# Attention heads in pairs, with the products regrouped to 512 moving columns

**Profiler page.** One profiled execution on the slowest core, in us unless ns is written; L12 is line 12 of the kernel. 1 busy time (PEld: TensorE's weight loads), 2 busy tenths in 40 slices (PEclk: granted clock), 3 DMA queues, 4 the chain that ended last, 5 costly groups with the idle time before them and its releaser, 6 DMA issues.

```text
span 421.0 us, 7537 instructions; the slowest of 8 cores (419.4 to 421.0 us)
## 1 busy us (share of the span) xinstructions
PE 407.0 (97%) x3010; PEld 388.1 (92%) x3010; DVE 307.3 (73%) x520; ACT 180.5 (43%) x325; POOL 125.3 (30%) x102
## 2 busy tenths in 40 slices
PE   6996999999999999999999999999999999999994
PEld 6996989999899998999899998999989998999783
DVE  1688687677856887487875878668884878658895
ACT  3631595116831277303851158312673038610752
POOL 2986382102701054100711018010450007200380
PEclk9998799999999999999999999999999999999998
DMA  7922311100000001000000000110000100000000
GB/s 188 294 69 68 90 44 26 26 0 2 19 9 27 2 0 26 0 26 2 0 26 27 0 2 0 26 26 0 2 26 1 26 2 0 2 2 0 2 0 25
DMA packets 6497, 11.74 MB, mean 28 GB/s; under 512 B 704, under 2 KB 1216, under 8 KB 6464
## 3 DMA queue, kind: packets, MB, share of 16 engines
q1 hardware_dynamic: 6464, 11.28, 9.5%
HBM read 11.01 MB, written 0.26 MB: 27 GB/s over the span
## 4 chain that ended last, share of the span: by engine, by line
PE 86%; DVE 6%; DMA 3%; POOL 2%; issue 1%; ACT 1%; SPq 0%; DVEq 0%
PE ring L436 21%; PE ring L437 21%; PE ring L438 21%; PE ot_acc L436 7%; PE ot_acc L438 7%; PE ot_acc L437 7%; DMA scores<-operands 2%; DVE running_max L592 2%; PE ring L488 2%; POOL wk_split L346 2%; DVE scores L589 1%; DMA raw<-operands 1%; DVE vv L573 1%; ACT vv L396 1%; PE shift_row L495 0%
## 5 line engine op out<-in xcount | busy, mean ns | idle before, releaser
L396 ACT ACTIVATE kt<-ring 128x512 fp32r<-128x512 f32 x64 | 38.0, 596 | 119.7 <-PE ring L438 119.7
L436 PE MATMUL ring<-xt,wk_split 128*128 128x256 f32 x256 | 75.1, 293 | 2.2 <-POOL wk_split L346 1.1
L436 PE MATMUL ot_acc<-pt,vv 128*128 128x256 f32 x256 | 73.8, 288 | 0.2
L437 PE MATMUL ring<-xt,wk_split 128*128 128x256 f32 x256 | 73.4, 287 | 0.0
L438 PE MATMUL ring<-xt,wk_split 128*128 128x256 f32 x256 | 73.3, 286 | 0.0
L436 PE MATMUL ring<-qt,kt 128*128 128x256 f32 x256 | 72.8, 285 | 0.0
L437 PE MATMUL ring<-qt,kt 128*128 128x256 f32 x256 | 72.4, 283 | 0.0
L438 PE MATMUL ring<-qt,kt 128*128 128x256 f32 x256 | 72.4, 283 | 0.0
L438 PE MATMUL ot_acc<-pt,vv 128*128 128x256 f32 x256 | 72.4, 283 | 0.0
L437 PE MATMUL ot_acc<-pt,vv 128*128 128x256 f32 x256 | 72.4, 283 | 0.0
L628 DVE TENSOR_TENSOR pt<-scores,pt 128x512 fp32r<-128x512 f32 x64 | 49.4, 776 | 22.5 <-ACT pt L407 22.5
(11 more groups left out here) (92 smaller groups left out, 847.8 us busy)
## 6 DMA issues: line engine op xcount, KB each, us to landing
raw<-operands SPq DMA_DIRECT2D x25, 256.0 KB, 2.7
scores<-operands SPq DMA_DIRECT2D x8, 256.0 KB, 7.2
bias<-adj SPq DMA_DIRECT2D x8, 256.0 KB, 9.0
y<-x_res SPq DMA_DIRECT2D x1, 256.0 KB, 3.2
out<-y SPq DMA_DIRECT2D x2, 128.0 KB, 2.0
```

The costliest lines, as they stand in the source:

```text
L396: nc.scalar.activation(dst[0], src, ACT.Copy, scale=factor).then_inc(hi_ready, 1)
L436: nc.tensor.matmul(dst, lhs(1), rhs(0), start=first, stop=False)
L437: nc.tensor.matmul(dst, lhs(0), rhs(1), start=False, stop=False)
```

**Starting point.**

| | before |
|---|---|
| time, median of 3 runs | 421.53 us (421.43 to 422.23) |
| span of the profiled execution, slowest core | 421.0 us (cores: 419.4 to 421.0) |
| TensorE matmul busy | 407.0 us (97%), 3010 instructions |
| VectorE busy | 307.3 us (73%), 520 |
| ScalarE busy | 180.5 us (43%), 325 |
| GpSimd busy | 125.3 us (30%), 102 |
| TensorE's share of the chain that ended last | 86% |

**Task.**

```python
q = (x @ Wq).reshape(h, n, d)        # x 2048x256, Wq 256x2048; h = 8, n = 2048, d = 256
k = (x @ Wk).reshape(h, n, d)
v = (x @ Wv).reshape(h, n, d)
a = jnp.einsum('hnd,hmd->hnm', q, k) * d ** -0.5
a = a + adj + adj
a = jnp.where(adj == 0.0, -1000000.0, a)
a = jax.nn.softmax(a, axis=-1)
a = jnp.where(adj == 0.0, 0.0, a)
out = jnp.einsum('hnm,hmd->hnd', a, v).transpose(1, 0, 2).reshape(n, h * d)
x = layernorm(x + out @ Wout, eps=1e-05)
```

**Change tried.** Two heads are worked at a time. q of both heads is one matmul chain of 512 columns (2 x 256 queries). The keys are no longer projected: q is multiplied by a column block of Wk (item g), and the result by x (item s), which gives the scores. The values are no longer projected either: the probabilities are multiplied by x (item t) and the result by Wv (item o). All four have 512 moving columns; only the output product (out) and the transposes are narrower. A pair is worked in four steps of two key blocks; the softmax of a pair's four steps runs while g and s of the next pair are computed. Sums and maxima are taken over 1024 elements at a time and folded once per pair. x is also loaded untransposed (xr), and the order of the loads is new.

The core of the diff (the lines taken out are those of the functions printed above):

```diff
+PAIR = 2
+PAIRS = HEADS // PAIR
+GROUPS = BLOCKS // 2
+STEPS = PAIRS * GROUPS
+CHUNKS = GROUPS * KC
+SLOTS = CHUNKS * PAIR
...
+def scores_of(s):
+    items = []
+    for kt in range(KC):
+        items += [("s", s, kt, h) for h in range(PAIR)]
+        if s % GROUPS or kt:
+            items.append(("peak", s, kt))
+    return items
+def probabilities(s):
+    a = [[("cut", s, c), ("exp", s, c)] for c in range(4)]
+    b = [[("hi", s, c), ("lo", s, c)] for c in range(4)]
+    return [a[0] + a[1] + b[0], a[2] + b[1], a[3] + b[2], b[3]]
...
 def schedule():
+    items = prologue()
+    for s in range(GROUPS, STEPS + GROUPS):
+        p, u = divmod(s, GROUPS)
+        t, late = s - GROUPS, s >= STEPS
+        own = p - 1
+        soft = probabilities(t)
+        if u == 0:
+            if not late:
+                items += [("q", p, 0)]
+                if p == 1:
+                    items += [("top", 0)]
+                    items += [("q", p, 1), ("shift", 0)]
+                else:
+                    items += [("shift", own)]
+                    items += [("out", own - 1, 0, i) for i in range(TILES)]
+                    if ("wout", 2 * own - 1) in LOADS and 2 * own - 1 < WQ_HOME_FROM:
+                        items += splits(("wout", 2 * own - 1))
+                    items += [("q", p, 1)]
+            else:
+                items += [("shift", own)]
+                items += [("out", own - 1, h, i) for i in range(TILES) for h in range(PAIR)]
+                items += splits(("wout", 2 * own), ("wout", 2 * own + 1))
+            items += soft[0] + soft[1]
+            g = groups_of(s) if not late else []
+            for n in range(len(g)):
+                items += [g[n]] + (soft[n + 2] if n < 2 else [])
+            if late:
+                items += soft[2] + soft[3]
+            if not late and p >= 2:
+                items += [("out", own - 1, 1, i) for i in range(TILES)]
+        elif not late:
+            g = groups_of(s)
+            items += [g[0]] + soft[2] + [g[1]] + soft[3] + g[2:]
+        if s < STEPS - 1:
+            items += transfers(t, 0) + transfers(t, 1)
+            if u == GROUPS - 1:
+                items += [("sumfold", own), ("sums", own)]
+                items += splits(("xr", 2 * p), ("xr", 2 * p + 1))
+            items += sums_of(t) if u < GROUPS - 1 else []
+            items += scores_of(s)
+        elif s == STEPS - 1:
+            items += transfers(t, 0)
+            items += scores_of(s)
+            items += transfers(t, 1) + [("sumfold", own), ("sums", own)]
+            items += splits(("xr", 2 * p), ("xr", 2 * p + 1))
+        else:
+            items += [("t", t, h, dc) for dc in range(KC) for h in range(PAIR)]
+        o = [("o", t, dc, m) for dc in range(KC) for m in range(KC)]
+        after = probabilities(t + 1) if u < GROUPS - 1 else [[], [], [], []]
+        if u == GROUPS - 1 and not late:
+            if p + 1 < PAIRS:
+                items += splits(("xt", 2 * p + 2), ("xt", 2 * p + 3))
+            items += [("fold", p)] + o[:3] + [("ot", own, 0), ("top", p), o[3], ("ot", own, 1)]
+        elif not late:
+            items += after[0] + o[:2] + after[1] + o[2:]
+            if u == 1:
+                if p == 1:
+                    items += splits(("wout", 0))
+                else:
+                    items += splits(("wout", 2 * own))
+                    if p == PAIRS - 1:
+                        items += splits(("wout", 2 * own + 1))
+        elif u < GROUPS - 1:
+            items += after[0] + o[:1] + after[1] + o[1:2] + after[2] + o[2:3] + after[3] + o[3:]
+        else:
+            items += [("sumfold", own), ("sums", own)]
+            items += o[:3] + [("ot", own, 0), o[3], ("ot", own, 1)]
+            items += [("out", own, h, i) for i in range(TILES) for h in range(PAIR)]
+        if late and u < GROUPS - 1:
+            items += sums_of(t)
+    return items
...
+        xt = sb("xt", [P, 2, KC, PAIR * ROWS], F32R)
+        xr = sb("xr", [P, 2, PAIR, KC, HIDDEN], F32R)
+        qt = sb("qt", [P, 2, KC, BANK], F32R)
+        gt = sb("gt", [P, 2, KC, 2, BANK], F32R)
+        tt = sb("tt", [P, 2, KC, 2, BANK], F32R)
+        pt = sb("pt", [P, 4, 2, BANK], F32R)
+        raw = sb("raw", [P, 2, BANK])
+        scores = sb("scores", [P, SLOTS, BANK])
...
+            def query(x):
+                p, m = x[1:]
+                if m == 0:
+                    wait_for_split(pe, LOAD_NO["wq", 0])
+                    wait_for_split(pe, LOAD_NO["xt", PAIR * p])
+                    wait_for_split(pe, LOAD_NO["xt", PAIR * p + 1])
+                for kc in range(KC):
+                    last = product(bank_of(x), lambda part: wq_split[:, part, kc, m * P:(m + 1) * P],
+                                   lambda part: xt[:, part, kc, :], kc == 0, kc == KC - 1)
                 return last
+            def group(x):
+                s, b, ec = x[1:]
+                p, u = divmod(s, GROUPS)
+                if b == ec == 0:
+                    pe.wait_ge(bank_free, BANK_NO["q", p, 1] + 1)
+                col = (2 * u + b) * HIDDEN + ec * P
+                if p == 0 and ec == 0:
+                    wait_for_split(pe, LOAD_NO["wk", 2 * u + b])
                 for kc in range(KC):
+                    last = product(bank_of(x), lambda part: wk_split[:, part, kc, col:col + P],
+                                   lambda part: qt[:, part, kc, :], kc == 0, kc == KC - 1)
                 return last
+            def score(x):
+                s, kt, h = x[1:]
+                if kt == h == 0:
+                    pe.wait_ge(bank_free, BANK_NO["g", s, 1, 1] + 1)
+                keys = slice(h * ROWS + kt * P, h * ROWS + (kt + 1) * P)
+                cols = slice(h * ROWS, (h + 1) * ROWS)
+                for ec in range(KC):
+                    last = product(two(bank_of(x)), lambda part: xt[:, part, ec, keys],
+                                   lambda part: group_tile(s)[:, part, ec, :, cols], ec == 0, ec == KC - 1)
                 return last
+            def transfer(x):
+                s, h, dc = x[1:]
+                if s % GROUPS == 0 and dc == 0:
+                    wait_for_split(pe, LOAD_NO["xr", s // GROUPS * PAIR + h])
+                for kt in range(KC):
+                    if dc == 0:
+                        pe.wait_ge(pt_ready, 4 * s + h * KC + kt + 1)
+                    last = product(bank_of(x), lambda part: xr[:, part, h, kt, dc * P:(dc + 1) * P],
+                                   lambda part: pt[:, h * KC + kt, part, :], kt == 0, kt == KC - 1)
+                return last
+            def weigh(x):
+                s, dc, m = x[1:]
+                p, u = divmod(s, GROUPS)
+                if m == 0:
+                    pe.wait_ge(bank_free, max(BANK_NO["t", s, h, dc] for h in range(PAIR)) + 1)
+                if p and u == 0 and dc == 0:
+                    pe.wait_ge(ot_ready, (p - 1) * KC + m + 1)
+                for b in range(2):
+                    if p == 0 and dc == 0 and m == 0:
+                        wait_for_split(pe, LOAD_NO["wv", 2 * u + b])
+                    col = (2 * u + b) * HIDDEN + m * P
+                    last = product(ot_acc[:, m, :], lambda part: wv_split[:, part, dc, col:col + P],
+                                   lambda part: tt[:, part, dc, b, :], u == dc == b == 0,
+                                   u == GROUPS - 1 and dc == b == 1)
+                if u == GROUPS - 1 and dc == 1:
+                    last.then_inc(ot_full, 1)
...
+            def queries_first(x, tile):
+                for h in range(PAIR):
+                    for i in range(TILES):
+                        n = h * TILES + i
+                        last = nc.tensor.transpose(bank_of(x)[:, n * P:(n + 1) * P],
+                                                   tile[:, h, 0, i * P:(i + 1) * P], ident[:, :])
                 return last
+            def shift(p):
+                pe.wait_ge(top_ready, p + 1)
+                for h in range(PAIR):
+                    for i in range(TILES):
+                        n = h * TILES + i
+                        last = nc.tensor.transpose(shift_row[:, n * P:(n + 1) * P],
+                                                   running_max[:, h, 0, i * P:(i + 1) * P], ident[:, :])
                 last.then_inc(shift_full, 1)
...
+            def bias_scores(x):
+                s, kt, h = x[1:]
+                k, n = s % GROUPS * KC + kt, slot(s, kt, h)
+                if s < GROUPS and h == 0:
+                    dve.wait_ge(bias_ready, k + 1)
+                if s < GROUPS and ("slot", n) in HOMES:
+                    wait_for_split(dve, max(m for m, home in enumerate(HOMES) if home == ("slot", n)))
+                if s >= GROUPS:
+                    dve.wait_ge(pool_summed, SUM_NO["sum", s - GROUPS, kt if s % GROUPS else 1] + 1)
+                dve.wait_ge(bank_full, BANK_NO[x] + 1)
```

(182 more changed lines are left out.)

471 lines of the change are left out of this document (157 added, 314 removed).

**Forecast.** TensorE was taken to bound the kernel: 421.5 us, minus 15 for merged matmuls, minus 3 for fewer transposes, plus 3.5 for waiting in the last pair and the tail, gives 407 us, range 400 to 415.

**Effect.** The edit cost 15.8% of the run time.

The changed kernel takes 489.52 us (median of 4, 488.7 to 498.66) against 421.88 us: the ratio is 1.158 (95% interval 1.1545 to 1.1617). It is 16% slower where 3% faster was forecast. In some executions part of the cores show a lower granted clock and take some per cent longer; the ratios leave those executions out, and the last two experiments are judged by their other cores.

The account below looks back on a forecast made before the run.

Parts of the forecast that it names:

- The saving of the wide matmuls: TensorE's stream: 1200 pairs of narrow matmuls merged, minus 15 us; transposes fall from 80 to 48, minus 3 us.
- Its demand of 35 in 48 us becomes about 35 in 46, which still fits: VectorE beside TensorE's stream: same elements in as many 512-wide operations, 0.776 us for the dearest, so no time added.
- The last pair: End of the kernel: softmax no longer hidden by value steps, 2 us of waiting, and 1 to 2 us more in the tail.
- The clock: Granted clock, 1.00 from 108 to 156 us before: no term in the sum, a drop named only for the slower outcome.
- its case for the other side: Four pair boundaries: softmax waits of about 5 us each, clock pulled down, over 18 us, giving 424 us; chance of slower 0.06.

Follow-up runs that it names:

- the last two experiments: Two edits of the changed kernel: TensorE's wait for p taken away, 478.65 us; each GpSimd sum done as two of 512 elements, 487.98 us.

**Why the prediction was wrong.**

The forecast was 407 us (400 to 415); the changed kernel took 489.5 us against 421.9 before. The step that failed is the one that took VectorE's work over from the kernel before, and with it the price of the last pair.

**Main cause.** The softmax of a pair reaches TensorE late, for two reasons that act on the same operation, the low part of p on VectorE. First, GpSimd's sums of the exponentials, now 1024 elements wide and released by the fourth exponential of each step, run just when that operation is due, and its mean length goes from 776 to 1468 ns (VectorE's busy time for the 64 of them from 49.4 to 93.7 us). Second, the new list hands each chunk of scores from VectorE to ScalarE to VectorE with nothing in between, so VectorE stands idle 59.0 us ahead of those operations (22.5 before). With the sums held back until the low parts are made, the kernel took 438.6 us; with only the softmax items put in another order (the next chunk's exponential and high part ahead of this chunk's low part), 444.9 us; with both, 421.9 us. These two account for 67.6 of the 82.5 us by which the forecast missed. TensorE's waits fell with them from 64.5 to 21.3 us, and its mean granted clock rose from 0.931 to 0.985.

**The saving of the wide matmuls: right.** The forecast was that one matmul of 512 columns every 0.2275 us replaces two of 256 at 0.120 us each, and transposes fall from 80 to 48: 18 us less. Measured, they start 0.227 us apart, and a pair's stream, worked out from that, adds up to 93.9 us against the 98.8 us that two heads took before, some 20 us over four pairs. All of it and more was lost again to waiting and to the lower clock.

**"Its demand of 35 in 48 us becomes about 35 in 46, which still fits": this step failed.** It said that VectorE, busy 35 us in each 48 us of the kernel before, would have the same work in 46 us and keep up. It took the mean length of the dearest operation, 776 ns, from the kernel before as a property of the operation. But that mean, with a median of 694 and a longest of 1769 ns, already held 13 meetings with GpSimd among 64 operations, and the change moved and widened GpSimd's part. Between two pairs' maxima VectorE was busy 82.3 of 109.1 us, and 70.5 of 97.2 us in the kernel with both causes taken away. So the demand of 35 us a head was right for VectorE's own work, and wrong once the meetings changed. And a busy share under 80% did not mean that it kept up: it idled for ScalarE, then had its whole list late. With TensorE's wait for p taken away and all else left, four cores with a granted clock of 0.952 to 0.959 still took 466 to 468 us, and on one of them TensorE waited 36.7 us for the low parts of g (the queries times a block of Wk) and of t (the probabilities times x).

**The last pair: right in kind, far too small.** The forecast put 2 us of waiting there, as nothing but old output products is left to hide its softmax, and 1 to 2 us in the tail. From the last maxima to the end the kernel took 97.8 us; with both causes taken away, 67.0 us; this stretch alone holds 30.8 us of the loss. One step there takes 19.6 us (419.6 to 439.2 us), while its products need 48 matmuls of 0.227 us, 10.9 us: each of four chunks passes the subtraction of the maximum, the exponential, the high and the low part in turn, some 2.5 us each, two of the low parts are held for another 1.9 us each, and the low parts of t come on top.

**The clock was at nothing in the sum.** The forecast named it only in its case for the other side (5 us of waiting for the softmax at each of four boundaries between pairs, and a lower clock behind them, 424 us). That case had the right mechanism, and the time still came 65.5 us above it: TensorE waited 2.6 to 4.2 us for p in the first step of each pair, but also some 1.2 us in most of the later steps and 4.5 us or more in each later step of the last pair. The mean granted clock of the slowest core fell from 0.989 to 0.931, from TensorE at 2.4 GHz nearly throughout to 1.2 GHz for about 14% of the span; if TensorE had been busy in all of that, it would have lost 34 us. The drops stand behind waits: behind the last maxima, where TensorE is busy 67.1 of 97.1 us, the clock is 0.81 in the mean; from 167.2 to 276.3 us, where it is busy 98.5 of 109.1 us, it is 0.97. With both causes gone it is back at 0.981 to 0.989 over the cores.

**What is left of the miss.** The kernel with the late sums and the new softmax order takes 421.9 us, not 407. There TensorE waits 21 us in all, where it waited 8 us before and the forecast had added 2: 4.7 us for the low part of q ahead of the first product with Wk of each pair, 2.4 us at the start for the low part of x, since q now needs three loads split, 3.5 us at 63.6 us for GpSimd's low part of the second pair's x, 4.8 us for p, 3.8 of it for the first p of the last pair. Between the maxima of two pairs it takes 97.3 us where the stream needs 93.9. What each of these waits costs by itself was not tried. The stream's 20 us less and 13 us more of waiting would give 415 us; the other 7 us stay open.

The SBUF page of the Trainium skill, "SBUF — State Buffer", section "Who interferes with whom", states that VectorE and GpSimd share one port pair as an exclusive lock, held for the whole instruction, which a VectorE instruction with two SBUF inputs contends for against a GpSimd instruction that reads SBUF. The traces agree: the low part of p, with both inputs in SBUF, took 2.54 us beside a sum, and the low part of g, with one in PSUM, 0.68 us.

**What to carry to other kernels.**

Before adding up an engine's work, look at the spread of its operations' lengths, and not only at the mean, and ask for each that reads two operands from SBUF which GpSimd operation it will now meet, and how wide that is: here, holding GpSimd's sums back until VectorE had made what TensorE needs gave 51 us, and leaving nearly all of the sums out gave 46 us. When a chunk passes between two in-order engines several times, put the next chunk's steps between its own in both lists. And a regrouping that saves 3% of the bounding engine's stream can lose more than that in the last unit of work, which has nothing behind it to hide its latency: price that one as a chain rather than as busy time.

**What the runs showed of the hardware.**

- In these traces a VectorE operation with both operands in SBUF that starts while a GpSimd operation is under way lasts beyond the end of that one, whatever its own size. All 28 such low parts of p (512 elements) ended 0.55 us after it; the shortest of the other 36 took 676 ns. Of the operations on 512 elements with one operand in PSUM that started in the same way, 50 in all, none took over 0.70 us. An addition of 4 elements per partition took 1.21 us and ended at 159.98 us, beside GpSimd's low parts of x, the second of which ended at 159.97 us (L420 below). The same operation on 2 elements took 161 ns in the mean in the kernel before:

```profile
158.06 0.68 DVE L751 TENSOR_TENSOR masked_part<-masked,masked_exp 128x4 f32<-128x4 f32 x1
158.77 1.21 DVE L753 TENSOR_TENSOR denom<-masked_part,exp_sum 128x4 f32<-128x4 f32 x1
```

```profile
157.42 2.55 POOL L420 TENSOR_TENSOR xr<-raw,xr 128x512 fp32r<-128x512 f32 x2 [2.48 <-ACT xr L475]
```

  GpSimd loses too, but less: its sums of 1024 elements took 2544 ns in the mean beside the low parts of p, and 2403 ns when held back.
- A matmul of this kind (fp32r, a new weight tile each time) costs 13 to 14 ns over its columns at 2.4 GHz at either width: 0.120 us for 256 columns, of which 0.107 are columns, and 0.227 us for 512, of which 0.213 are. "TensorE: Matmul & The Clock Gate" in the Trainium skill, section "Wait — 56ns, not 53.3ns?", has about 2.5 ns per matmul over its columns for warm matmuls back to back; this stream of fp32r matmuls, each with its own weight load, measures 13 to 14 ns, and the measurement decides.
